# Operands in PSUM, rows turned by ScalarE and one-hot maps kept in DRAM, in a four-layer graph network

**Trace summary.** How to read it: one execution, slowest core, us unless ns; L and a number is a source line. 1 busy time by engine, 2 the same in 40 slices (tenths; PEclk the granted TensorE clock), 3 DMA queues, 4 the chain that set the end, 5 groups by cost and what they waited for, 6 DMA issues and landing times. The chain is left out here.

```text
span 23928.9 us, 168154 instructions
## 1 busy us (share of the span) xinstructions
PE 4261.4 (18%) x39931; PEld 3440.8 (14%) x40127; DVE 12293.0 (51%) x30963; ACT 4968.8 (21%) x6105; POOL 14923.5 (62%) x14057
## 2 busy tenths in 40 slices
PE   2666200000031000005100053000351000561001
PEld 2444100000020000003100053000351000530001
DVE  7888533333324666666444484444573443832332
ACT  0444100000003656653000052000250000620000
POOL 0677677777746888883677704777316777016775
PEclk7888655555555555555555576555675555755555
DMA  3111122222211222221333373333463332832221
GB/s 121 50 47 44 50 52 52 48 51 51 52 31 58 89 97 93 93 97 56 86 99 99 84 247 119 99 100 101 149 210 92 99 99 77 269 122 66 52 52 37
DMA packets 1327711, 2147.00 MB, mean 90 GB/s; under 512 B 970393, under 2 KB 984268, under 8 KB 1315100
## 3 DMA queue, kind: packets, MB, share of 16 engines
q1 hardware_dynamic: 847996, 1158.51, 15.3%
q0 software_dynamic: 447392, 568.69, 10.8%
q10 hardware_dynamic: 32256, 419.08, 4.4%
HBM read 1248.70 MB, written 896.59 MB: 90 GB/s over the span
## 5 line engine op out<-in xcount | busy, mean ns | idle before, releaser
L1168 POOL DMA_INDIRECT rows<-table,index x4704 | 4441.8, 944 | 2006.5 <-issue 1500.5
L2208 POOL DMA_INDIRECT rows<-table,index x4704 | 4682.5, 995 | 1534.3 <-issue 1504.1
L1190 DVE TENSOR_TENSOR_SCAN rows<-keep,carry,rows 128x28 f32<-128x28 f32 x10752 | 1930.1, 259 | 4016.7 <-DMA rows<-table,index 4016.7
L1643 POOL DMA_INDIRECT rows<-table,index x1568 | 2930.9, 1869 | 529.9 <-issue 485.5
L2242 DVE TENSOR_TENSOR_SCAN fill<-keep,carry,fill 128x28 f32<-128x28 f32 x10752 | 1928.9, 259 | 549.0 <-DMA fill<-fill 549.0
L1004 POOL DMA_INDIRECT src_spare<-send,rank_i x1568 | 1509.4, 963 | 1083.8 <-DVE rank_i L918 598.3
L1245 POOL DMA_INDIRECT rows<-scanned,index x588 | 557.5, 948 | 2482.2 <-ACT index L1233 2304.9
L2248 DVE TENSOR_TENSOR fill<-rows,fill 128x1792 f32<-128x1792 f32 x168 | 340.8, 2029 | 2639.9 <-DMA rows<-table,index 2639.9
L1271 PE MATMUL extra<-carry,spills 128*128 128x64 f32 x1176 | 270.6, 423 | 6580.2 <-DVE spills L1254 6580.2
L2394 PE MATMUL found<-pieces,low 128*128 128x98 bf16 x14112 | 1207.4, 244 | 936.5 <-DVE high L2412 936.5
L1271 PE MATMUL extra<-mask_carry,spills 128*128 128x1 f32 x588 | 130.9, 351 | 6585.4 <-DVE spills L1254 6585.4
(11 more groups left out here) (360 smaller groups left out, 16269.3 us busy)
## 6 DMA issues: line engine op xcount, KB each, us to landing
scanned<-sums ACTq DMA_DIRECT2D x56, 4620.0 KB
low<-lows_d SPq DMA_DIRECT2D x224, 896.0 KB, 4.4
rows<-table,index POOLq DMA_INDIRECT x10976
high<-highs_d SPq DMA_DIRECT2D x224, 686.0 KB
scanned<-rows SPq DMA_DIRECT2D x168, 896.0 KB
fill<-fill SPq DMA_DIRECT2D x168, 896.0 KB, 8.4
xrows<-rows SPq DMA_DIRECT2D x168, 896.0 KB
rows<-xrows SPq DMA_DIRECT2D x168, 896.0 KB, 5.0
```

The source lines that it names most:

```text
L1168: pool.indirect_dma_start(out=rows[s][:, k, :], out_offset=None, in_=table, in_offset=at_rows(index[s][:, k:k + 1])).then_inc(c.gathered[s ...
L1190: st.mark(nc.vector.tensor_tensor_scan(rows[s][:, :, f], keep[s][:], rows[s][:, :, f], carry[:, f:f + 1], ALU.mult, ALU.add))
L1643: pool.indirect_dma_start(out=rows[s][:, k, :], out_offset=None, in_=c.table1, in_offset=at_rows(index[s][:, k:k + 1])).then_inc(c.gathere ...
L2208: pool.indirect_dma_start(out=rows[s][:, k, :], out_offset=None, in_=c.table2, in_offset=at_rows(index[s][:, k:k + 1])).then_inc(c.gathere ...
```

**Old kernel.**

| what | value |
|---|---|
| time, median of 3 runs | 23,925.45 us (23,922.32 to 23,927.95) |
| the profiled execution's own time | 23,930.7 us |
| its span | 23,928.9 us |
| busy, whole span | GpSimd 62%, VectorE 51%, ScalarE 21%, TensorE 18% |
| attention edges: gathers (L1643) | 1,568, mean 1,869 ns, from 7,420 to 10,892 us |
| attention edges: whole stage | about 7,420 to 10,935 us, 56 slots |
| attention edges: a head's copy out (L1605) | 3,546 ns |
| edge logits: gathers (L2208) | 4,704, mean 995 ns, median 944 ns |
| edge logits: reduce, one input in SBUF (L2252) | 2,020 ns |
| weighted sum: rows turned by ScalarE, 1,792 elements (L2355) | 3,368 ns |
| weighted sum: factor copied from contiguous `keep`, 1,792 elements (L2351) | 1,701 ns |
| weighted sum: multiply of contiguous rows, 1,792 elements (L2428) | 2,018 ns |
| weighted sum: scans (L2432) from 13,900 to 14,500 us | 48, one to a slot |
| weighted sum: the second comparison, for `high` (L2412) | 1,146 ns |

**Task.**

```python
# attention, per edge and head
e = leaky_relu(a_src[src] + a_dst[dst], 0.2)
emax = segment_max(e, dst); e = exp(e - emax[dst]); esum = segment_sum(e, dst)
out = segment_sum(x[src] * (e / (esum[dst] + 1e-16))[:, :, None], dst).mean(axis=1) + bias
# diffusion, three times
f1 = relu(x[row] @ nb_W[l] + nb_b[l]); f2 = relu(x[col] @ self_W[l] + self_b[l])
h = relu(concatenate([f1, f2]) @ att1_W[l] + att1_b[l])
mask = clip(sigmoid((h @ att2_W[l] + att2_b[l])[:, 0]) * (ZETA - GAMMA) + GAMMA, 0, 1)
d = clip((segment_sum(mask, row) + 1e-6) ** -0.5, 0, 10)
x = segment_sum((mask * d[row] * d[col])[:, None] * x[col], row); out = out + x
```

**Patch.** In `attention_edges` ScalarE turns a slot's rows once into `across` (for slot 1 ahead of the last head's copy out of slot 0), and VectorE multiplies that for every head; the exponentials are written to PSUM (`power`), by head; `fall` is laid out by head; `factor` becomes one tile in PSUM, written after the scan before; the gathered rows are free once they are turned and the scores are read. In `edge_logits` the scans write to `own` in PSUM and `w2` is copied to PSUM; in layer 0 it also makes the one-hot maps, which it stores in DRAM. `weighted_sum` loads the stored maps in all three layers and compares no more.

```diff
 attention_edges:
+        across = [c.sb(f"across{s}", [P, F1, K], ctx=ctx) for s in range(2)]
-        factor = [c.sb(f"factor{b}", [P, F1, K + 1], ctx=ctx) for b in range(2)]
+        factor = c.ps("factor", [P, F1, K + 1], ctx=ctx)
+        power = [c.ps(f"power{s}", [P, 512], ctx=ctx) for s in range(2)]
-        fall = c.sb("fall", [P, K + 1, HEADS], ctx=ctx)
-        power = c.sb("power", small, ctx=ctx)
+        fall = c.sb("fall", [P, HEADS, K + 1], ctx=ctx)
                     def begin(n):
                         s, h, b, m = n // HEADS, n % HEADS, n % 2, n // 2
-                        act.wait_ge(c.taken[b].sem, c.taken[b].at(HEADS * i + m))
-                        nc.scalar.activation(factor[b][:], spread(fall[:, :, h][:, None, :], [P, F1, K + 1]), ACT.Copy)\
-                            .then_inc(c.act_gave2.sem, 1)
+                        last, at = (n - 1) % 2, (n - 1) // 2
                         act.wait_ge(c.copied[b].sem, c.copied[b].at(HEADS * i + m))
                         nc.scalar.activation(line[b][:, :, 0], sums[1 - s][:, K - 1, h, 0:F1], ACT.Copy)\
                             .then_inc(c.act_gave2.sem, 1)
+                        act.wait_ge(c.taken[last].sem, c.taken[last].at(HEADS * i + (at + 1)))
+                        nc.scalar.activation(factor[:], spread(fall[:, h, :][:, None, :], [P, F1, K + 1]), ACT.Copy)\
+                            .then_inc(c.act_gave2.sem, 1)
+                    def turn(i, s):
+                        act.wait_ge(c.dve_gave2.sem, c.dve_gave2.at(2 * i + s - 1))
+                        act.wait_ge(c.gathered[s].sem, c.gathered[s].at(16 * K * i + 16 * K))
+                        nc.scalar.activation(across[s][:], rows[s][:, :, 0:F1].rearrange("p k f -> p f k"), ACT.Copy)\
+                            .then_inc(c.mapped[s].sem, 1)
                     for s in range(2):
+                        if s == 0:
+                            turn(i, 0)
...
+                        nc.scalar.activation(power[s][:, 0:K * HEADS].rearrange("p (h k) -> p k h", h=HEADS), score[:], ACT.Exp)\
+                            .then_inc(c.act_gave.sem, 1)
...
                         last = s * HEADS + HEADS - 1
+                        if s == 0:
+                            turn(i, 1)
                         end(last)
   GpSimd, before a slot's gathers:
+                        pool.wait_ge(c.mapped[s].sem, c.mapped[s].at(i))
   VectorE:
-                        st.mark(nc.vector.tensor_copy(target_carry[:], target[s][:, K - 1, :]))
+                        st.then(nc.vector.tensor_copy(target_carry[:], target[s][:, K - 1, :]))
+                        dve.sem_inc(c.computed[s].sem, 1)
...
-                            st.then(nc.vector.tensor_tensor(line[b][:, :, 1:K + 1],
-                                                            rows[s][:, :, 0:F1].rearrange("p k f -> p f k"),
-                                                            spread(power[:, :, h][:, None, :], [P, F1, K]), ALU.mult))
+                            st.then(nc.vector.tensor_tensor(line[b][:, :, 1:K + 1], across[s][:],
+                                                            spread(weights[:, h, :][:, None, :], [P, F1, K]), ALU.mult))
                             if h == HEADS - 1:
-                                dve.sem_inc(c.computed[s].sem, 1)
+                                dve.sem_inc(c.dve_gave2.sem, 1)
...
-                                                         factor[b][:].rearrange("p f k -> p (f k)"),
+                                                         factor[:].rearrange("p f k -> p (f k)"),

 edge_logits:
+    maps = l == 0
+        own = c.ps("own", [P, K, D], ctx=ctx)
+        w2 = c.ps("w2", [P, D], ctx=ctx)
   SyncE, after the load of fill:
+                        if maps:
+                            at = 2 * K * i + s * K
+                            sp.wait_ge(c.moved_in[s].sem, c.moved_in[s].at(32 * i))
+                            sp.dma_start(low[s][:], everywhere(c.lows_d, at, P)).then_inc(c.fetched[s].sem, 16)
+                            sp.dma_start(high[s][:], everywhere(c.highs_d, at, NC)).then_inc(c.fetched[s].sem, 16)
+                            sp.wait_ge(c.mapped[s].sem, c.mapped[s].at(i + 1))
+                            sp.dma_start(c.low_maps[:, bass.ds(at, K), :], low[s][:].rearrange("p (j e) -> p j e", e=P))\
+                                .then_inc(c.moved_in[s].sem, 16)
+                            sp.dma_start(c.high_maps[:, bass.ds(at, K), :], high[s][:].rearrange("p (j e) -> p j e", e=P))\
+                                .then_inc(c.moved_in[s].sem, 16)
   VectorE:
-                            st.mark(nc.vector.tensor_tensor_scan(fill[s][:, :, f], keep[s][:], fill[s][:, :, f],
+                            st.mark(nc.vector.tensor_tensor_scan(own[:, :, f], keep[s][:], fill[s][:, :, f],
                                                                  carry[:, f:f + 1], ALU.mult, ALU.add))
+                        if maps:
+                            dve.wait_ge(c.fetched[s].sem, c.fetched[s].at(32 * i + 32))
+                            nc.vector.tensor_scalar(low[s][:], low[s][:], c.lane[:], None, ALU.is_equal)
+                            nc.vector.tensor_scalar(high[s][:], high[s][:], c.lane[0:NC, :], -BIG, ALU.not_equal, ALU.mult)\
+                                .then_inc(c.mapped[s].sem, 1)
-                        st.then(nc.vector.tensor_tensor(fill[s][:], rows[s][:, :, 0:D], fill[s][:], ALU.add))
+                        st.then(nc.vector.tensor_tensor(fill[s][:], rows[s][:, :, 0:D], own[:], ALU.add))
-                                                               in1=spread(c.w2[l][:][:, None, :], [P, K, D]),
+                                                               in1=spread(w2[:][:, None, :], [P, K, D]),

 weighted_sum (pick_out, the two comparisons per slot, is gone from VectorE):
-                        sp.dma_start(low[s][:], everywhere(c.lows_d, at, P)).then_inc(c.fetched[s].sem, 16)
-                        sp.dma_start(high[s][:], everywhere(c.highs_d, at, NC)).then_inc(c.moved_in[s].sem, 16)
+                        sp.dma_start(low[s][:], c.low_maps[:, bass.ds(at, K), :].rearrange("p j e -> p (j e)"))\
+                            .then_inc(c.fetched[s].sem, 16)
+                        sp.dma_start(high[s][:], c.high_maps[:, bass.ds(at, K), :].rearrange("p j e -> p (j e)"))\
+                            .then_inc(c.moved_in[s].sem, 16)
-                        pe.wait_ge(c.pe_may[s].sem, c.pe_may[s].at(i + 1))
+                        pe.wait_ge(c.fetched[s].sem, c.fetched[s].at(16 * i + 16))
+                        pe.wait_ge(c.moved_in[s].sem, c.moved_in[s].at(16 * i + 16))
```

More of the change, by code:

```diff
@@ L120, in __init__ @@
         self.copied = [signal(f"copied{s}") for s in range(2)]
-        self.pe_may = [signal(f"pe_may{s}") for s in range(2)]
         self.dve_step = signal("dve_step")
@@ L1606, in end @@
                                              ACT.Copy).then_inc(c.copied[b].sem, 1)
+                    def turn(i, s):
[3 more added lines that the diff above has]
+                            .then_inc(c.mapped[s].sem, 1)
                     for s in range(2):
+                        if s == 0:
+                            turn(i, 0)
                         act.wait_ge(c.dve_gave.sem, c.dve_gave.at(2 * (2 * i + s) + 1))
-                        nc.scalar.activation(power[:], score[:], ACT.Exp).then_inc(c.act_gave.sem, 1)
+                        nc.scalar.activation(power[s][:, 0:K * HEADS].rearrange("p (h k) -> p k h", h=HEADS), score[:], ACT.Exp)\
+                            .then_inc(c.act_gave.sem, 1)
                         act.wait_ge(c.dve_gave.sem, c.dve_gave.at(2 * (2 * i + s) + 2))
-                        nc.scalar.activation(fall[:, 1:K + 1, :], gap[:], ACT.Exp).then_inc(c.act_gave.sem, 1)
+                        nc.scalar.activation(fall[:, :, 1:K + 1].rearrange("p h k -> p k h"), gap[:], ACT.Exp)\
+                            .then_inc(c.act_gave.sem, 1)
                         act.wait_ge(c.act_gave.sem, c.act_gave.at(2 * (2 * i + s) + 2))
@@ L1619, in _ @@
                         last = s * HEADS + HEADS - 1
+                        if s == 0:
+                            turn(i, 1)
                         end(last)
                         act.wait_ge(c.copied[last % 2].sem, c.copied[last % 2].at(HEADS * i + (last // 2 + 1)))
-                        act.wait_ge(c.computed[s].sem, c.computed[s].at(i + 1))
+                        act.wait_ge(c.dve_gave2.sem, c.dve_gave2.at(2 * i + (s + 1)))
                         act.dma_start(out[:, bass.ds(2 * K * i + s * K, K), :],
@@ L1636, in _ @@
                         pool.wait_ge(c.computed[s].sem, c.computed[s].at(i))
+                        pool.sem_inc(c.pool_turn.sem, 1)
+                        pool.wait_ge(c.mapped[s].sem, c.mapped[s].at(i))
                         pool.sem_inc(c.pool_turn.sem, 1)
@@ L1661, in _ @@
```

(63 more changed lines are left out.)

**Outcome.** New time over old: 0.9236, so faster.

The kernel after takes 22,099.04 us (median of 4 runs, 22,080.62 to 22,114.95) against 23,925.87 us before: a ratio of 0.9236 with a 95% interval of 0.922 to 0.9252, 1,827 us less. 22,230 us was predicted, with a range of 22,020 to 22,620. The profiled execution has a span of 22,093.8 us, against 23,928.9.

A forecast was written before the change was run, and what follows sets the result against it. With PSUM lifting the gathers' stall, VectorE and ScalarE were to pace the attention edges, and transfers the weighted sums. Savings of 1,250, 175 and 270 us, together 1,695, gave 22,230 us, range 22,020 to 22,620.

The forecast's parts named there:

- Attention edges: Attention edge pass: a slot falls from 62.8 to about 40.5 us, 22.3 x 56 = 1,250 us saved.
- That PSUM lifts the stall: Attention edges: a factor or weights in PSUM lift the gathers' stall; gathers then need 28 x 1.25 = 35 us.
- 14 gathers under 42 us of head work: Attention edges before: a slot has 14 gathers under its 42 us of head work and 14 more behind it.
- the chain of VectorE and ScalarE: Attention edges: with the stall lifted, this chain sets the pace, at about 40.5 us a slot.
- a head, from one multiply to the next: Attention edges: a head takes about 6.4 us against 7.6, with a shorter multiply and factor copy.
- exposed in every other slot: Attention edges: ScalarE's turn of the rows adds 3.4 us, exposed in slot 0.
- Edge logits: Diffusion layers' edge pass: slot of 36.8 us falls to about 35.3 in layers 1 and 2, layer 0 nearly unchanged; 175 us saved.
- Weighted sums: Weighted sum: two comparisons of 1.15 us leave, a slot falls from 12.5 to 10.9 us; 1.6 x 168 = 270 us saved.
- The floor carried over from before: Weighted sum: transfers, busy 0.82 of the time, hold a slot at 10.25 us or more; 10.9 taken.
- The strongest case for a slower kernel: Whole kernel: stalls stay, heads no shorter, turns add 190 us, maps delay layer 0 by 170 us: 24,285 us; slower: 0.03.
- The case in which PSUM lifts no stall: Attention edges: only some 5 us a slot saved, kernel at about 23,300 us; no chance given.

**Why the prediction was right, and where its sizes were off.**

**The main cause.** Most of the gain is that GpSimd's gathers no longer wait for VectorE. Before, each multiply and each scan of the attention edges read two inputs from SBUF, and a gather that began under one ended 0.7 to 0.8 us after it, so gathers took 1,869 ns on average and a slot 62.5 us. With the scan's factor and the exponentials in PSUM they take 947 ns and a slot 39.3 us. With these two operands alone put back into SBUF the kernel took 22,994 us against 22,099, and 878 us of that are in the attention edges. The same holds in the edge logits: with their scanned sums and weights alone back in SBUF the kernel took 22,359 us, and the three stages were 243 us longer. Together these are 1,121 us, against the 1,835 us between the two profiled executions. In the Trainium skill, the page "SBUF — State Buffer", section "Who interferes with whom", says that a VectorE instruction with two SBUF inputs contends with a GpSimd instruction that reads SBUF; these runs agree for long instructions. The stall came back in the same gathers: 3.85 us under a scan with both operands back, and 2.10 us under a multiply with the exponentials alone back, instead of 0.94.

**Attention edges, 1,250 us predicted, 1,283 measured.** That PSUM lifts the stall was inferred from gathers that stay at 0.94 us under a reduce with one SBUF input, and held. One reading behind it was wrong: the prediction counted 14 gathers under 42 us of head work in a slot, and the trace before has 10 under 38.7 us and 18 behind them. The saving did not rest on that count. The pace did pass to the chain of VectorE and ScalarE: a head, from one multiply to the next, was predicted at 6.4 us and took 6.15. Without the turned rows the multiply took 3.43 us instead of 2.03 and the slot 43.7 us; the stage was 248 us longer, and the kernel took 22,375 us. The effects do not add up one by one. With the stall gone and the multiply still long the stage was 1,035 us shorter than before, and the turn then gave 248. With shorter heads and the stall left it was 406 us shorter, and PSUM then gave 878. In either order PSUM is the larger part. The adjacent layout from which ScalarE copies the factor was in all of these runs, so its own share is not shown.

The turn, ScalarE's copy of a slot's rows into the order of the multiply, takes 3.4 us; it was predicted to be exposed in every other slot, and that term was too small. Against the kernel without the turn, the time from a slot's last scan to the next multiply is 3.4 us longer ahead of slot 0 (9.62 against 6.20), but also 1.7 us longer ahead of slot 1 (6.72 against 5.04): slot 1's turn starts behind another copy of ScalarE and then delays the last copy by 2.2 us. The shorter heads made up for it, so it is in part luck that this stage's total came out so close. With the turn moved behind that copy the time to the next multiply was 7.07 us instead of 6.72, and the attention scans took 9.4 us longer in all, so placing the turn ahead of the copy is worth next to nothing.

**Edge logits, 175 us predicted, 181 measured.** Layers 1 and 2 gave 79 and 80 us (84 each predicted), layer 0 gave 22 net. Layer 0 takes 57.6 us more than its sisters: the two comparisons that make the maps lengthen the gathers that overlap them by 1.0 us a slot, 57 us in all. The extra transfers, which raise the busy share of the queues from 0.40 to 0.66, delay no gather that a slot waits for.

**Weighted sums, 270 us predicted, 347 measured: the term that was mis-sized.** The prediction let the transfers hold a slot at 10.9 us, since they had been busy 0.82 of a slot of 12.5 us. The slot took 10.50 us, 2.1 less than the 12.60 before. The two comparisons had taken 2.13 us of VectorE from the start of the first to the start of the next operation, and the gaps of VectorE stayed at about 1.0 us a slot:

```profile
14000.72 1.15 DVE L2410 TENSOR_SCALAR low<-low,lane 128x3584 bf16<-128x3584 bf16 x1
14001.78 1.15 DVE L2412 TENSOR_SCALAR high<-high,lane 98x3584 bf16<-98x3584 bf16 x1
14002.85 2.02 DVE L2428 TENSOR_TENSOR line<-across,weigh 128x1792 f32<-128x1792 f32 x1
```

The transfers rose to 0.91 busy and did not bind: with a fifth of them taken away they were busy 0.67 of the time, and the stage took the same 577.7 us. The floor carried over from before was itself too high: 0.82 of 12.5 us is 10.25 us, while after the change the same 3.4 MB a slot kept the queues busy for 0.91 of 10.5, or 9.6 us.

**The sum.** Between the profiled executions the time fell by 1,835 us, 140 more than the 1,695 predicted: 34 in the attention edges, 6 in the edge logits, 77 in the weighted sums and 23 outside these stages. Of the 23, 12 lie behind the last weighted sum. That stretch took 2,834 to 2,865 us in runs that leave it alone, so they are not put down to the change.

The strongest case for a slower kernel did not come about in any part: the stalls under the multiplies and scans went, heads got shorter, and the maps' transfers cost layer 0 nothing that can be seen beside the comparisons. The case in which PSUM lifts no stall was put at about 23,300 us, with 5 us a slot saved in the attention edges. With the stall back in the attention edges alone a slot took 55.2 us, 7.3 less than before, and the kernel 22,994 us. With the 243 us of the edge logits added, about 23,240 us is an estimate for that case, so it was priced about right.

**What to carry to other kernels.**

Where GpSimd issues gathers beside VectorE, compare a gather's mean duration with its shortest. Here a mean twice the minimum (1,869 against 938 ns) was the sign that VectorE's long two-input operations were in its way. Moving one operand of each to PSUM gave that back without making the operation itself longer or shorter. The timeline tells which operations to take first: in the attention edges the 4.09 us scan held a gather for longer than the 2.03 us multiply did. The 2.1 us a slot taken from the pacing engine came off whole, as nothing else reached the full length of the slot; transfers that were busy 0.91 of the time were no floor.

**What the runs showed of the hardware that was not expected.**

- Comparisons in bf16 with one SBUF tensor input and a per-partition scalar (1.15 us for 3,584 elements) hold gathers too. Two of them in a row take 2.2 us, and a gather that begins under the first ended 0.1 us after the second, at 1.81 us, while a gather under a 2.02 us f32 reduce with one input stays at 0.94. A single SBUF input is thus not enough to leave the gathers alone. The Trainium skill, in the same section of "SBUF — State Buffer", lists `tensor_scalar` among the operations that can enter a two-port mode and so contend; the trace of the kernel after agrees:

```profile
11530.66 1.15 DVE L2299 TENSOR_SCALAR low<-low,lane 128x3584 bf16<-128x3584 bf16 x1
11531.19 1.81 POOL L2238 DMA_INDIRECT rows<-table,index  x1 [0.30 <-issue]
11531.73 1.15 DVE L2300 TENSOR_SCALAR high<-high,lane 98x3584 bf16<-98x3584 bf16 x1
```

- Short scans with two SBUF inputs hardly slow the gathers. In the edge logits before, a slot has a run of 64 scans of 28 elements in 11.5 us; of some 545 gathers of layer 1 that fell under them, 6 took over 1.02 us, none over 1.06, and the median stayed at 0.94.
- ScalarE's copy of a broadcast row into `factor` took 3.67 us from elements 20 bytes apart and 1.77 us from adjacent ones, at the same 1,885 elements; with the factor in SBUF it took 1.79 us, so the layout did this and not PSUM.
- The scan took 4.085 us with its factor in PSUM and 4.087 us with both inputs in SBUF.
